# Attention scores in two 64-row tiles at once, with six score banks as a ring of three pairs

## The diff under test

Heads 0 and 1 of a pair now lie in rows 0 to 47 and 64 to 111 of both Qt and Kt (the two rows after each hold the maximum, against rows of K at one), so that the products of the two heads use the upper and the lower 64 rows of the array, and each writes a bank of its own. Qt loses its second copy. The mask is added by two products of 64 rows for each head of the pair, the second of them over 64 columns of each block, where one over 128 rows was used per head and block. A job now covers a pair: there are 20 exponential and 22 maximum jobs in a slice instead of 40 and 44, and both kinds take their places in one ring of three pairs of banks. ScalarE and VectorE read both banks of a pair in one instruction. GpSimd masks the third and fourth key blocks of two pairs together, after the second. The diff, cut:

```diff
-TROWS = TERMS * 2 * HD
+TROWS = TERMS * HD
-EXP_BANKS, MAX_BANKS = 3, 3
-NX = 5 * PAIRS
+RING = 3
+NX = 5 * PAIRS // 2
+NJ = 11 * PAIRS // 4
...
+def ring_order():
+    halves = []
+    for step in range(PAIRS):
+        e = 5 * (step // 2) + 2 * (step % 2)
+        pair = (step - 1) % PAIRS
+        m = [0, 2, 5, 7][pair % 4] + 11 * (pair // 4)
+        ex = [("e", e + n, step, n) for n in range(2 + step % 2)]
+        mx = [("m", m + n, pair, 3 - n) for n in range([2, 3, 2, 4][pair % 4])]
+        if step % 2:
+            halves += [[ex[0], mx[0], ex[1]], [mx[1], ex[2]]]
+        else:
+            halves += [[mx[0], ex[0], mx[1]], [ex[1], *mx[2:]]]
+    return halves
...
-                    sp.dma_start(Qt[hh:TROWS:2, par, hh, js, :], src[0]).then_inc(s[f"fill{hf}"], 16)
+                    rows = slice(64 * hh, 64 * hh + TROWS)
+                    sp.dma_start(Qt[rows, par, js, :], src[0]).then_inc(s[f"fill{hf}"], 16)
...
+            def max_scores(owner, par, index, pair, qt, place):
...
+                w = P * (qt + 1)
+                heads = {3: 1, 2: 1, 1: 2, 0: 4}[qt]
+                banks = slot_banks(place)
+                for e in range(heads):
+                    j = pair - heads + 1 + e
+                    for hh, bank in enumerate(banks):
+                        rows = slice(64 * hh, 64 * hh + TROWS)
+                        pe.matmul(bank[:, e * w:e * w + w], Qt[rows, par, j, P * qt:P * qt + P], Kt[rows, par, j, 0:w],
+                                  start=(e == 0), stop=False, skip_group_check=True)
+                for half in range(2):
+                    n = P - 64 * half
+                    for hh, bank in enumerate(banks):
+                        rows = slice(64 * hh, 64 * hh + 64)
+                        o = bank[:, 0:heads * w].rearrange("p (e n) -> p e n", e=heads)[:, :, w - n:w]
+                        mm = pe.matmul(o, halves[rows, half, :], causal[rows, 0:n].unsqueeze(1).to_broadcast([64, heads, n]),
+                                       start=False, stop=(half == 1), skip_group_check=True)
+                mm.then_inc(s["job_ps"], 1)
...
+            def scores(b, par, index, pair, what, place):
...
+                for j, kt, col in blocks:
+                    for hh, bank in enumerate(slot_banks(place)):
+                        rows = slice(64 * hh, 64 * hh + TROWS + MROWS)
+                        mm = pe.matmul(bank[:, col:col + KT_N[kt]], Kt[rows, par, j, P * kt:P * kt + P], Qt[rows, par, j, P * kt:T],
+                                       start=True, stop=True)
+                mm.then_inc(s["score_ps"], 1)
+
+            def free_slot(i, place, m):
+                back = place - RING
+                while back >= 0 and not m and PLACES[back][1][0] == "m" and PLACES[back][0] > 1:
+                    back -= RING
+                half, (kind, index, _, _) = PLACES[back]
...
+                if kind == "e":
+                    pe.wait_ge(s["score_free"], NX * body + index + 1 + FILLED)
+                else:
+                    pe.wait_ge(s["job_free"], NJ * (body + (half > 1)) + index + 1)
...
+                    banks = S[:, 2 * slot:2 * slot + 2, :]
...
+                    act.activation(o, banks, ACT.Exp, scale=SCALE).then_inc(s["score_free"], 1)
...
+                dve.tensor_reduce(o, S[:, 2 * slot:2 * slot + 2, 0:heads * w].rearrange("p h (e n) -> p h e n", e=heads), axis=AX_X,
+                                  op=ALU.max, negate=True).then_inc(s["job_free"], 1)
```

More of the change, by code:

```diff
@@ L46 @@
 KT_N = [T - P * t for t in range(QT)]
-EXP_BANKS, MAX_BANKS = 3, 3
-NX = 5 * PAIRS
-LAG = 3
+RING = 3
+NX = 5 * PAIRS // 2
+NJ = 11 * PAIRS // 4
+FILLED = 2
 PROJ_STEPS = (3, 5, 6, 8)
@@ L52 @@
 VALUE_STEPS = (7, 10, 14)
-JOBS4 = 11
-NJ = JOBS4 * H // 4
 CH = 256
@@ L86 @@
 TABLES = COLS["ident"][0]
+def ring_order():
[11 more added lines that the diff above has]
+    return halves
+HALVES = ring_order()
+FIRST_MAXIMA = [job for jobs in HALVES[2:] for job in jobs if job[0] == "m"]
+PLACES = [(half, job) for half, jobs in enumerate(HALVES) for job in jobs]
+FIRST_OF_HALF = [sum(len(jobs) for jobs in HALVES[:half]) for half in range(H)]
 def adaln_moe_block(nc, d, out):
@@ L102, in adaln_moe_block @@
         identb = sb("identb", [P, P], BF16)
-        causal = sb("causal", [P, P], BF16)
+        masks = sb("masks", [P, 3 * P], BF16)
+        causal = masks[:, 0:P]
+        halves = masks[:, P:3 * P].rearrange("p (n q) -> p n q", n=2)
         sameb = sb("sameb", [P, P], BF16)
@@ L131, in adaln_moe_block @@
         parts = sb("parts", [P, 2, 3, T], BF16)
-        Qt = sb("Qt", [P, 2, 2, PAIRS, T], BF16)
+        Qt = sb("Qt", [P, 2, PAIRS, T], BF16)
         Kt = sb("Kt", [P, 2, PAIRS, T], BF16)
@@ L171, in adaln_moe_block @@
         ACCt = ACC.rearrange("p b (a f) -> p (b a) f", f=D)
-        Qf = Qt[:, 0].rearrange("p h j t -> p (h j t)").bitcast(F32)
+        Qf = Qt[:, :, :, :].rearrange("p h j t -> p (h j t)").bitcast(F32)
         iota = Qf[:, 0:CAP]
@@ L179, in adaln_moe_block @@
         fnm = Qf[:, 1700:1700 + QT * NB]
-        Q1 = Qt[:, 1].rearrange("p h j t -> p (h j t)").bitcast(F32)
+        Q1 = Kt[:, :, :, :].rearrange("p h j t -> p (h j t)").bitcast(F32)
         sgnR, magR, gbb = [Q1[:, NB * D * n:NB * D * (n + 1)].rearrange("p (b n) -> p b n", b=NB) for n in range(3)]
@@ L209, in adaln_moe_block @@
         S = ctx.enter_context(nc.psum_tensor("S", [P, 8, 512], F32))
-        MISC = [S[:, EXP_BANKS + MAX_BANKS + n, :] for n in range(2)]
+        MISC = [S[:, 2 * RING + n, :] for n in range(2)]
         PROJ_BANK, X_BANK, V_BANK, H2_BANK, ROUTE_BANK, OUT_BANK, ATT_BANK = (1, 1, 0, 0), 1, 0, 1, 1, 0, 0
@@ L251, in _ @@
             for tile, name in ((wq4[:, :, :], "wq4"), (bq4[:, :], "bq4"), (wv[:, :], "wvT"), (identb[:, :], "identb"),
-                               (causal[:, :], "causal"), (sameb[:, :], "sameb"), (boc[:, :], "bo"), (wr[:, :], "wr")):
+                               (masks[:, :], "causal"), (sameb[:, :], "sameb"), (boc[:, :], "bo"), (wr[:, :], "wr")):
                 sp.dma_start(tile, d[name]).then_inc(s["w_in"], 16)
@@ L281, in fill @@
                     src = [qk_scr[par, t, hh].rearrange("s (f j) t -> (s f) j t", j=PAIRS)[:, js] for t in range(2)]
-                    sp.dma_start(Qt[hh:TROWS:2, par, hh, js, :], src[0]).then_inc(s[f"fill{hf}"], 16)
-                    sp.dma_start(Kt[hh:TROWS:2, par, js, :], src[1]).then_inc(s[f"fill{hf}"], 16)
+                    rows = slice(64 * hh, 64 * hh + TROWS)
+                    sp.dma_start(Qt[rows, par, js, :], src[0]).then_inc(s[f"fill{hf}"], 16)
+                    sp.dma_start(Kt[rows, par, js, :], src[1]).then_inc(s[f"fill{hf}"], 16)
             def max_out(b, hf):
@@ L288, in max_out @@
                 if not isinstance(b, int) or b > 0:
-                    wait(f"m_in{hf}", 16 * b)
+                    wait(f"m_in{hf}", 32 * b)
                 sp.dma_start(m_scr[hf].rearrange("m hh j t -> (m hh j) t"), mrow[:, :]).then_inc(s["mrow_out"], 16)
@@ L294, in max_rows @@
                 wait("mrow_out", 16 * (2 * b + hf + 1))
-                sp.dma_start(Qt[TROWS:TROWS + MROWS, par, :, 4 * hf:4 * hf + 4, :], m_scr[hf]).then_inc(s[f"m_in{hf}"], 16)
+                for hh in range(2):
+                    first = 64 * hh + TROWS
+                    sp.dma_start(Qt[first:first + MROWS, par, 4 * hf:4 * hf + 4, :], m_scr[hf, :, hh]).then_inc(s[f"m_in{hf}"], 16)
             def den_in(sl, par):
@@ L446, in project_v @@
                 mm.then_inc(s["v_ps"], 1)
[L448 to L468, removed]
@@ new lines, in slot_banks @@
+            def slot_banks(place):
+                return [S[:, 2 * (place % RING) + hh, :] for hh in range(2)]
+            def max_scores(owner, par, index, pair, qt, place):
+                if qt == 3 and pair % 4 == 0:
+                    pe.wait_ge(s[f"fill{pair // 4}"], 64 * owner + 64)
+                w = P * (qt + 1)
[15 more added lines that the diff above has]
+                mm.then_inc(s["job_ps"], 1)
@@ L476, in turn_max @@
                 mm.then_inc(s["mT_ps"], 1)
[L478 to L500, removed]
+            def scores(b, par, index, pair, what, place):
+                if what == 0 and pair % 4 == 0:
+                    pe.wait_ge(s[f"m_in{pair // 4}"], 32 * b + 32)
+                blocks = [[(pair, 0, 0)], [(pair, 1, 0), (pair, 3, KT_N[1])], [(pair - 1, 2, 0), (pair, 2, KT_N[2])]][what]
+                for j, kt, col in blocks:
[4 more added lines that the diff above has]
+                mm.then_inc(s["score_ps"], 1)
@@ new lines, in free_slot @@
+            def free_slot(i, place, m):
[3 more added lines that the diff above has]
+                half, (kind, index, _, _) = PLACES[back]
+                body = i if back >= 0 else i - 1
+                if kind == "e":
+                    pe.wait_ge(s["score_free"], NX * body + index + 1 + FILLED)
+                else:
```

(108 more changed lines are left out.)

## The program it belongs to

```
# x: 8 slices of 512 tokens x 128; 16 heads of 8 channels; 8 experts
h = layernorm(x) * (1 + ca) + sa
q, k, v = rope(h @ Wq.T + bq), rope(h @ Wk.T + bk), h @ Wv.T + bv
att = where(tril, q @ k.T / sqrt(8), -inf);  att = softmax(att)
x = x + ga * ((att @ v) @ Wo.T + bo)
h = layernorm(x) * (1 + cb) + sb
x = x + gb * layernorm(moe_top2(h), affine)   # experts with a capacity
```

## Baseline

| | |
|---|---|
| median of three runs | 736.1 us (734.86 to 737.95) |
| span of the profiled execution | 738.3 us |
| TensorE matmul busy | 513.6 us (70%) |
| VectorE busy | 455.3 us (62%) |
| GpSimd busy | 412.0 us (56%) |
| ScalarE busy | 285.9 us (39%) |
| TensorE share of the chain that ended last | 45% |

### Its profile

One profiled execution on the slowest core, in us unless ns is written; L12 is line 12 of the kernel. 1 busy time (PEld: TensorE's weight loads), 2 busy tenths in 40 slices (PEclk: granted clock), 3 DMA queues, 4 the chain that ended last, 5 costly groups with the idle time before them and its releaser, 6 DMA issues.

```text
span 738.3 us, 12924 instructions
## 1 busy us (share of the span) xinstructions
PE 513.6 (70%) x3745; PEld 308.4 (42%) x3745; DVE 455.3 (62%) x1211; ACT 285.9 (39%) x509; POOL 412.0 (56%) x512
## 2 busy tenths in 40 slices
PE   1648798998999979999899972300249878867200
PEld 1214355555555545545455431100126656656200
DVE  6669567877788877796767114577755544411147
ACT  1421545664665746666565740000003322222013
POOL 4480265374664746647555451590065888887744
PEclk9969989998999999999999995555559988898755
DMA  7076614425144251442510105000012344443354
GB/s 204 16 185 163 177 18 100 111 45 149 20 89 122 44 131 37 89 122 44 147 22 13 27 17 132 15 7 0 0 42 59 70 72 69 69 71 35 29 125 115
DMA packets 66973, 55.38 MB, mean 75 GB/s; under 512 B 13924, under 2 KB 61028, under 8 KB 66596
## 3 DMA queue, kind: packets, MB, share of 16 engines
q1 hardware_dynamic: 58472, 48.17, 25.9%
q0 software_dynamic: 8448, 6.49, 6.7%
HBM read 30.02 MB, written 24.62 MB: 74 GB/s over the span
## 4 chain that ended last, share of the span: by engine, by line
PE 45%; DVE 15%; issue 13%; POOL 11%; DMA 8%; SPq 4%; ACT 3%; DVEq 1%; POOLq 0%; ACTq 0%
PE S L511 9%; PE S L465 8%; PE S L486 8%; POOL acc_scr L1039 6%; PE S L520 5%; PE S L440 4%; PE S L467 3%; DVE rope L1345 2%; DVE nmx L1162 2%; POOL PT L1027 2%; DMA acc_scr<-PT,Qt 2%; PE S L678 1%; ACT PT L742 1%; DMA Kt<-qk_scr 1%; PE S L542 1%
## 5 line engine op out<-in xcount | busy, mean ns | idle before, releaser
L1162 DVE TENSOR_REDUCE nmx<-S 128x1 f32<-128x512 f32 (+3 forms) x352 | 205.8, 632 | 74.4 <-PE S L467 72.0
L742 ACT ACTIVATE PT<-S 128x512 f32<-128x512 f32 x320 | 169.1, 599 | 67.1 <-PE S L486 67.0
L908 POOL TENSOR_SCALAR_AFFINE_SELECT PT<-PT 128x256 f32<-128x256 f32 x256 | 94.9, 407 | 127.5 <-ACT PT L742 127.5
L465 PE MATMUL S<-Kt,Qt 96*128 96x512 bf16 (+3 forms) x512 | 129.3, 313 | 25.1 <-DVE nmx L1162 11.8
L486 PE MATMUL S<-Qt,Kt 98*128 98x512 bf16 (+3 forms) x512 | 95.3, 306 | 13.6 <-issue 7.0
L467 PE MATMUL S<-causal,identb 128*128 128x128 bf16 x512 | 99.9, 226 | 0.0
L1039 POOL DMA_INDIRECT acc_scr<-PT,Qt x48 | 76.1, 1585 | 19.2 <-issue 13.7
L1027 POOL DMA_INDIRECT PT<-h_scr,Qt x48 | 51.3, 1069 | 57.8 <-issue 51.0
L511 PE MATMUL S<-PT,V 128*32 128x512 f32 (+3 forms) x1056 | 80.2, 445 | 3.0 <-POOL PT L908 3.0
L465 PEld LDWEIGHTS S<-Kt,Qt 96*128 96x128 bf16 x512 | 51.4, 101 | 69.6 <-DVE nmx L1162 27.0
L486 PEld LDWEIGHTS S<-Qt,Kt 98*128 98x128 bf16 x512 | 43.4, 100 | 50.6 <-ACT PT L742 16.1
(11 more groups left out here) (177 smaller groups left out, 696.4 us busy)
## 6 DMA issues: line engine op xcount, KB each, us to landing
qk_scr<-parts SPq DMA_DIRECT2D x32, 192.0 KB, 2.8
Qt<-qk_scr SPq DMA_DIRECT2D x32, 192.0 KB, 3.2
Kt<-qk_scr SPq DMA_DIRECT2D x32, 192.0 KB, 3.6
qk_scr<-parts SPq DMA_DIRECT2D x32, 128.0 KB, 2.8
V<-in_w SPq DMA_DIRECT2D x16, 256.0 KB, 3.2
acc_scr<-RB SPq DMA_DIRECT2D x10, 256.0 KB, 3.6
RB<-rden_scr SPq DMA_DIRECT2D x36, 64.0 KB
h_scr<-h SPq DMA_DIRECT2D x9, 256.0 KB, 3.7
```

What stands on the lines that cost most here:

```text
L465: pe.matmul(bank[:, e * w:e * w + w], Qt[0:TROWS, par, g % 2, g // 2, P * qt:P * qt + P], Kt[0:TROWS, par, g // 2, 0:w], start=True, stop= ...
L742: act.activation(o, bank if k < 2 else bank.rearrange("p (h n) -> p h n", h=2), ACT.Exp, scale=SCALE)\
L908: pool.affine_select(out=blocks, in_=blocks, compare_op=ALU.is_ge, fill=0.0, base=0, pattern=[[0, 2], [1, P]], channel_multiplier=-1).then ...
L1162: dve.tensor_reduce(nmx[:, hf, qt, o + 1 - heads:o + 1], S[:, EXP_BANKS + n % MAX_BANKS, 0:heads * w].rearrange("p (e n) -> p e n", e=head ...
```

## Forecast, written ahead of the run

The prediction took TensorE to bound the attention loop. Of 9.7 us less TensorE work a slice, 5 us would reach the end in each of eight slices, about 40 us in all, giving 698 us (670 to 733).

## On the chip

New time over old: 1.0175, so slower.

The changed kernel takes 750.7 us (median; 745.69 to 752.2), the kernel before 737.0 us; the ratio is 1.0175, 95% interval 1.0131 to 1.0218. The profiled executions span 750.5 and 738.3 us.

What follows compares the result with a forecast made beforehand.

Steps and rivals of the forecast that it cites:

- TensorE sets the pace: Attention loop: TensorE is the limit, busy 42.7 of 45 us in a full window, against VectorE 36.0 and ScalarE 28.2.
- A slice loses 9.7 us of TensorE work, and 5 us of it reaches the end: Score and mask products: overlapping tiles cut TensorE from 21 to 11.4 us a slice; 5 us saved in each of eight.
- The round trip of the maxima through DRAM has less time to hide in: Maxima's trip through DRAM in a slice: less time to hide it, named as a cost without a size.
- The new price is the ring: Shared ring: unread maxima also stop exponentials, three jobs in flight; 2.4 to 2.5 us a half step, 39 to 40 a slice.
- The reads: VectorE's maxima: 1,024 elements take about 1.21 us; 22 fewer starts save 3.2 us, leaving 33 us of a slice.
- The other side: Attention loop: no tile overlap or a costly ring; masks add 1.8 us a slice, stalls 1 us; about 758 us, slower 0.14.

## Looking back

### Why the prediction was wrong

The forecast was 698 us (670 to 733), 40 us saved; the kernel became 14 us slower, 750.7 us.

**The main cause.** The change does free TensorE, but a slice was already within a few microseconds of being set by round trips that don't depend on TensorE's speed. The first of them ends in the fill of the next slice's Q and K. From ScalarE's copy of the maxima until K had landed, one slice of the kernel before took 14.6 us, and TensorE came to its first product with that K after 16.8 us. In the changed kernel the product ran 15.65 us after the copy, and TensorE had come to it after 13.2 us. TensorE waited 22.6 us for K in six slices, against 2.1 us before the change. With that wait alone taken away (the fills still made, but into a tile that nobody reads), the kernel took 740.4 us where the changed one takes 750.7 (737.0 before), and the six slices took 278.1 us where they took 294.9 (275.8 before). So this wait explains most of the slowdown. It doesn't explain why nothing was gained: with it away TensorE waited 37.9 us for maxima, and its clock was still below that of the kernel before.

**"TensorE sets the pace."** This was the step that failed. It was read from 42.7 busy of 45 us, which is a share of time and not a statement on what would end last if TensorE were faster. The chain of the kernel before had a stretch of some 7 us led by VectorE and its waits (from 216 to 224 us of the span), and the trace had two waits for K, of 0.7 and 1.4 us: signs that the next limits stood close.

**"A slice loses 9.7 us of TensorE work, and 5 us of it reaches the end."** The packed products went as forecast: two of 512 columns took 0.22 us together, as one did before. The Trainium skill, "TensorE: Matmul & The Clock Gate", part 3 on packing small matmuls, states that small matmuls placed in different row groups of the array run at the same time. The trace agrees. But a slice grew by 3.2 us on average (294.9 against 275.8 us in six). TensorE's waits in the six went from 17.6 to 55.5 us, 6.3 us more a slice. The rest of a slice, work and short gaps, fell by 3.1 us instead of 9.7.

**The clock was left out of the sum.** Averaged over the six slices, weighted by length, the granted clock went from 0.974 to 0.884. With two levels, that is 5% and 23% of the time at the lower one, 14 and 68 us. An estimate from these: products at half speed for 54 us more cost at most 27 us for the same work, or 4.5 us a slice, less what of it fell into waits. One part of it can be read directly: the value products are the same in both kernels, and their busy time in the six slices went from 56.7 to 69.6 us, 2.2 us a slice. The lower clock is a consequence of the wait for K in part only: without that wait its mean was 0.919, and with the maxima also read over 128 keys only it was 0.878. How much of the loss a steady clock would give back was not tried.

**"The round trip of the maxima through DRAM has less time to hide in."** This was named, with no number of its own. The one that bound was its neighbour behind it in the same queue, the write and fill of Q and K.

**"The new price is the ring."** This was right in part: TensorE's wait for maxima that VectorE hadn't read was 5.1 us before, in front of maximum products, and became 22.6 us in front of exponentials in the six slices, and 37.9 us when K no longer held it up. But it isn't what set a slice in the changed kernel. Cutting the reads to 128 keys took 73 us off VectorE's busy time in six slices and changed their length by 1.6 us. In the traces VectorE comes late to the maxima because of what stands ahead of them in its own order: two layer norms, one of them behind 1/std from GpSimd, and the reciprocal of the softmax sums, which waits for DRAM. That is read from the chain and not tested. With three banks for each reader instead of the ring, and one read a bank, the kernel took 784.7 us.

**The reads.** A read of 1,024 elements was put at 1.21 us; it took 1.213 us on VectorE. On ScalarE it took 1.019 us where two of 512 took 1.196.

**The other side.** "The tiles don't overlap, or the ring costs more than it gives", 758 us, came near the time by luck: its sum has TensorE's work unchanged and longer masks, and the tiles do overlap.

**What stays open.** With both waits taken away or shortened the kernel took 732.8 us in its one run, still 35 us above the forecast. The chain names the layer norms on VectorE, the sums' round trip and the half clock; no run tells their shares apart. The obvious rival was not tried: the tiles with the first product of the next slice left one half step later, where it was before. A half step took about 2.9 us, and the wait for K was 2.4 to 4.2 us in five slices and 7.7 us in the sixth, so the new order of products, and not the shorter products, may be what brought most of that wait. A run with every product issued twice, to show directly that the saved work is worth nothing, and one with the layer norm moved in VectorE's order, were not made either.

### What to carry to other kernels

An engine that is 95% busy in a loop bounds the loop only until it is made faster. Before work is taken from it, add up each round trip that closes over the loop (copy, DMA out, the issues ahead in the same queue, DMA in, first reader) and see how much shorter the period may get before one of them is on the path; here one slice had 2.2 us to spare. Then a shorter product is worth something only together with a shorter round trip, or one that starts earlier. Count as well where the trip's first reader stands: a new order that puts it one step forward takes that step off the time that the trip has.

When TensorE waits more, read its granted clock next to its waits: the work behind a wait can become dearer too. Here the same value products took 12.9 us more in six slices.

### What was not expected of the hardware

- The same fill of 192 KB, into rows 0 to 47 and 64 to 111 instead of every second of 96 rows, took 5.1 us to land for K and 4.6 for Q, against 3.6 and 3.2 before. The queue, its order and the bytes are the same, but the issues are shorter, 0.42 us where they were 0.59, so the transfers start closer together. From the first issue to the landing of K, four such fills took 5.4 us before and 6.2 after. Nothing here isolates the reason.
- The clock was lower with less work. With no wait for K and short reads of the maxima, TensorE was busy for 38.6 to 41.8 us in slices of 44 to 48 us, and its mean clock was 0.86 to 0.92; slices with 42.9 us busy of 45.2 before the change had 1.00. Shorter stops, such as those for maxima, remain in these slices; which of them matter is not shown.
- One stretch at half clock followed a stop of TensorE from 216 to 218 us. The clock was full until then, and the lower level (0.50) showed when products ran again: the mean was 0.71 in the next 2 us and 0.50 in the 2 us after.
